# Linear-attention feature scores: one float32 product of 32 rows in place of three float16 products

## The diff under test

The high and low parts of the features, the four functions that make them (two on ScalarE, two on GpSimd), their buffers and their semaphores go. The float32 key features get a ring of four blocks in place of one buffer. The feature scores read the float32 features directly, one matmul for each head and side where there were three.

```diff
-                        kf32 = sb("kf32", [P, GROUPS, P], F32, scope)
-                        kf_high = sb("kf_high", [P, RING, GROUPS, P], F16, scope)
-                        kf_low = sb("kf_low", [P, RING, GROUPS, P], F16, scope)
+                        kf32 = sb("kf32", [P, RING, GROUPS, P], F32, scope)
...
-                                    nc.gpsimd.tensor_tensor(kf_low[:, n % RING, :, :], kf32[:, :, :],
-                                                            kf_high[:, n % RING, :, :], ALU.subtract).then_inc(kf_low_ready, 1)
...
-                                    nc.gpsimd.tensor_tensor(qf_low[:, n % 2, :, :], qf32[:, n % 2, :, :],
-                                                            qf_high[:, n % 2, :, :], ALU.subtract).then_inc(qf_low_ready, 1)
...
                                 def feature_scores(n, g):
                                     if g == 0:
-                                        pe.wait_ge(qf_low_ready, n + 1)
-                                        pe.wait_ge(kf_low_ready, n + 1)
+                                        pe.wait_ge(qf32_ready, n + 1)
+                                        pe.wait_ge(kf32_ready, n + 1)
...
-                                    parts = ((kf_high, qf_high), (kf_high, qf_low), (kf_low, qf_high))
                                     last_side = sides(n)[-1]
                                     for side in sides(n):
                                         at = (n - side) % RING
                                         for gi in range(GS):
-                                            for i, (kf, qf) in enumerate(parts):
-                                                for bank, of, group, r in heads_of(g):
-                                                    if of == gi:
-                                                        m = nc.tensor.matmul(
-                                                            dst[:, bank, (2 * gi + side) * P:(2 * gi + side + 1) * P],
-                                                            kf[strip(r), at, group, :], qf[strip(r), n % 2, group, :],
-                                                            start=(side == 0 and gi == 0 and i == 0),
-                                                            stop=(side == last_side and gi == GS - 1 and i == 2))
+                                            for bank, of, group, r in heads_of(g):
+                                                if of == gi:
+                                                    m = nc.tensor.matmul(
+                                                        dst[:, bank, (2 * gi + side) * P:(2 * gi + side + 1) * P],
+                                                        kf32[strip(r), at, group, :], qf32[strip(r), n % 2, group, :],
+                                                        start=(side == 0 and gi == 0),
+                                                        stop=(side == last_side and gi == GS - 1))
                                     m.then_inc(f_product, 1)
...
-                                    nc.scalar.activation(kf_high[:, n % RING, :, :], kf32[:, :, :], ACT.Copy)\
-                                        .then_inc(kf_high_ready, 1)
...
-                                    nc.scalar.activation(qf_high[:, n % 2, :, :], qf32[:, n % 2, :, :], ACT.Copy)\
-                                        .then_inc(qf_high_ready, 1)
```

More of the change, by code:

```diff
@@ L1367, in attention_blocks @@
                         scaled_eps = sb("scaled_eps", [P, 1], F32, scope)
-                        kf32 = sb("kf32", [P, GROUPS, P], F32, scope)
-                        kf_high = sb("kf_high", [P, RING, GROUPS, P], F16, scope)
-                        kf_low = sb("kf_low", [P, RING, GROUPS, P], F16, scope)
+                        kf32 = sb("kf32", [P, RING, GROUPS, P], F32, scope)
                         kf_tok = sb("kf_tok", [P, 3, HEADS * STRIP], F32, scope)
                         qf32 = sb("qf32", [P, 2, GROUPS, P], F32, scope)
-                        qf_parts = [sb(f"qf_{part}", [P, 2, GROUPS, P], F16, scope) for part in ("high", "low")]
-                        qf_high, qf_low = qf_parts
                         neg_max = sb("neg_max", [P, GROUPS, PER_G], BF16, scope)
@@ L1412, in attention_blocks @@
                         log_loaded = S("log_loaded")
-                        kf_exp_ready, kf32_ready, kf_high_ready, kf_low_ready = S("kf_exp_ready"), S("kf32_ready"), S("kf_high_ready"), S("kf_low_ready")
+                        kf_exp_ready, kf32_ready = S("kf_exp_ready"), S("kf32_ready")
                         turned, qf32_ready, kf_tok_ready = S("turned"), S("qf32_ready"), S("kf_tok_ready")
-                        qf_high_ready, qf_low_ready = S("qf_high_ready"), S("qf_low_ready")
                         qs_product, qs_max = S("qs_product"), S("qs_max")
@@ L1455, in shift_features @@
                                                             ALU.subtract).then_inc(qf_shifted, 1)
-                                def low_features(n):
-                                    pool.wait_ge(qf_high_ready, n + 1)
-                                    wait(pool, f_product, GROUPS * (n - 1))
-                                    nc.gpsimd.tensor_tensor(qf_low[:, n % 2, :, :], qf32[:, n % 2, :, :],
-                                                            qf_high[:, n % 2, :, :], ALU.subtract).then_inc(qf_low_ready, 1)
                                 def output_bias(n):
@@ L1470, in _ @@
                                 nc.gpsimd.memset(v_ext[:, :, :, DH:DH + 1], 1.0).then_inc(cleared, 1)
-                                low_key_features(0)
                                 for n in range(NBLK):
@@ L1475, in _ @@
                                     shift_features(n)
-                                    low_features(n)
-                                    low_key_features(n + 1)
                             @block.sync
@@ L1534, in turn_features @@
                                     for g in range(GROUPS):
-                                        m = nc.tensor.transpose(dst[:, 1, g * P:(g + 1) * P], kf32[:, g, :], ident[:, :])
+                                        m = nc.tensor.transpose(dst[:, 1, g * P:(g + 1) * P], kf32[:, n % RING, g, :], ident[:, :])
                                     m.then_inc(turned, 1)
@@ L1798, in key_exponentials @@
                                         act.wait_ge(cleared, 1)
-                                    wait(act, kf_low_ready, n)
-                                    wait(act, turned, n)
-                                    nc.scalar.activation(kf32[:, :, :], log_blk[:, :, :], ACT.Identity,
+                                    wait(act, f_product, GROUPS * (n - 2))
+                                    wait(act, turned, n - 3)
+                                    nc.scalar.activation(kf32[:, n % RING, :, :], log_blk[:, :, :], ACT.Identity,
                                                          bias=scaled_eps[:, 0:1], scale=FSCALE).then_inc(kf32_ready, 1)
[L1805 to L1809, removed]
-                                    nc.scalar.activation(kf_high[:, n % RING, :, :], kf32[:, :, :], ACT.Copy)\
-                                        .then_inc(kf_high_ready, 1)
                                 def feature_exponentials(n):
@@ L1820, in turned_features @@
                                     wait(act, state_read, read_until(n - 2))
-                                    wait(act, qf_low_ready, n - 1)
+                                    wait(act, f_product, GROUPS * (n - 1))
                                     nc.scalar.activation(flat(qf32[:, n % 2, :, :]), dst[:, 0, :], ACT.Copy)\
@@ L1825, in turned_features @@
                                     nc.scalar.activation(kf_tok[:, n % 3, :], dst[:, 1, :], ACT.Copy).then_inc(kf_tok_ready, 1)
-                                def high_features(n):
-                                    act.wait_ge(qf32_ready, n + 1)
-                                    wait(act, f_product, GROUPS * (n - 1))
-                                    nc.scalar.activation(qf_high[:, n % 2, :, :], qf32[:, n % 2, :, :], ACT.Copy)\
-                                        .then_inc(qf_high_ready, 1)
                                 def context_turned(n, pair):
@@ L1871, in _ @@
                                 key_exponentials(0)
-                                high_key_features(0)
                                 for s in range(NBLK + 1):
@@ L1890, in _ @@
                                     if now:
-                                        high_features(s)
                                         lift(s)
@@ L1896, in _ @@
                                         key_exponentials(s + 1)
-                                        high_key_features(s + 1)
                                 context_turned(LAST, TURN_PAIR)
```

## The program it belongs to

```python
x = x + 0.5 * _L0_ffn_ref(_layernorm(x), ...)
x = x + _L0_attn_ref(_layernorm(x), ...)
x = x + 0.5 * _L0_ffn_ref(_layernorm(x), ...)
...
# in _L0_attn_ref; q_prime and k_prime are exp(log_feat - stab) + EPS, 24 features a head
q_prime, q_ls = _sb_features(q, proj, is_query=True)
k_prime, k_ls = _sb_features(k, proj, is_query=False)
global_out = jnp.einsum('bhlm,bhlmd->bhld', q_prime, kv)      # kv: running sum of k_prime x v
mask = _local_mask(l)                                          # keys j with i-128 <= j <= i
g_scores = jnp.einsum('bhmd,bhnd->bhmn', q_prime, k_prime) * SCALE + mask
global_qk = jnp.where(g_scores <= 0, 0.0, g_scores)
l_scores = jnp.einsum('bhmd,bhnd->bhmn', q, k) * SCALE + mask
...
out = jnp.einsum('bhmn,bhnd->bhmd', local_score, v) + global_out * g_prime_scale
```

## Baseline

| what | value |
| --- | --- |
| time, median of 3 runs | 1219.29 us (1214.42 to 1219.40) |
| the profiled execution's own time | 1217.39 us |
| span of the profiled execution | 1215.7 us |
| mean granted TensorE clock | 0.935 |
| TensorE (PE) matmuls busy | 1045.2 us, 86% of the span |
| VectorE (DVE) busy | 732.8 us, 60% |
| ScalarE (ACT) busy | 665.6 us, 55% |
| GpSimd (POOL) busy | 172.6 us, 14% |

### Profiler output for the unedited kernel

One profiled execution on the slowest core, in us unless ns is written; L12 is line 12 of the kernel. 1 busy time (PEld: TensorE's weight loads), 2 busy tenths in 40 slices (PEclk: granted clock), 3 DMA queues, 4 the chain that ended last, 5 costly groups with the idle time before them and its releaser, 6 DMA issues. The chain is left out here.

```text
span 1215.7 us, 39623 instructions
## 1 busy us (share of the span) xinstructions
PE 1045.2 (86%) x17006; PEld 684.3 (56%) x17006; DVE 732.8 (60%) x1694; ACT 665.6 (55%) x1316; POOL 172.6 (14%) x193
## 2 busy tenths in 40 slices
PE   4999973676785999999999999999999997799983
PEld 3454431333343677777777767777777775454441
DVE  6386897334334565656565656565656563258586
ACT  4676865333333545454545454545464543686787
POOL 2100000222222121212121221212121210000000
PEclk9999985888886899999999999999999999899987
DMA  6000000324243111111111111101111100000011
GB/s 215 1 1 1 1 1 1 130 104 153 102 161 109 38 34 39 34 38 34 35 37 36 37 45 26 48 25 47 25 47 25 47 4 2 1 1 1 18 53 69
DMA packets 87005, 55.47 MB, mean 46 GB/s; under 512 B 54704, under 2 KB 79280, under 8 KB 85680
## 3 DMA queue, kind: packets, MB, share of 16 engines
q1 hardware_dynamic: 86832, 52.95, 14.5%
HBM read 27.50 MB, written 25.17 MB: 43 GB/s over the span
## 5 line engine op out<-in xcount | busy, mean ns | idle before, releaser
L1961 DVE TENSOR_TENSOR feats<-pair,gmask 128x1024 f32<-128x1024 f32 x120 | 147.0, 1225 | 147.0 <-PE pair L1627 147.0
L1845 ACT ACTIVATE probs<-pair 128x1024 f32<-128x1024 f32 x120 | 122.0, 1017 | 159.4 <-PE pair L1703 158.5
L1941 DVE TENSOR_REDUCE neg_max<-pair 128x4 bf16<-128x640 f32 (+1 forms) x128 | 103.8, 811 | 49.7 <-PE pair L1579 39.6
L360 PE MATMUL ffn_ps<-ffn_act,packed 128*128 128x512 f32 x192 | 100.5, 648 | 0.0
L1460 POOL TENSOR_TENSOR qf_low<-qf,qf_high 128x512 f16<-128x512 f32 x32 | 37.3, 1165 | 391.4 <-ACT qf_high L1830 391.4
L322 PE MATMUL ffn_ps<-xn_ch,packed 128*128 128x512 f32 x192 | 92.6, 606 | 0.0
L1627 PE MATMUL pair<-qf_high,kf_high 32*128 32x128 f16 x992 | 90.3, 215 | 1.7 <-DVE v_ext L1912 0.5
L1627 PE MATMUL pair<-qf_high,kf_low 32*128 32x128 f16 x992 | 89.9, 215 | 0.0
L1627 PE MATMUL pair<-qf_low,kf_high 32*128 32x128 f16 x992 | 89.9, 215 | 0.0
L1654 PE MATMUL ps_local<-probs,v_ext 128*32 128x128 f32 x1984 | 68.8, 279 | 8.7 <-ACT probs L1845 7.9
L1003 POOL TENSOR_TENSOR qk_split<-ffn_yz,qk_split 128x1024 f16<-128x1024 f32 x16 | 34.0, 2122 | 290.6 <-ACT qk_split L1169 290.6
(11 more groups left out here) (255 smaller groups left out, 2509.2 us busy)
## 6 DMA issues: line engine op xcount, KB each, us to landing
log_blk<-log_k SPq DMA_DIRECT2D x32, 256.0 KB, 3.0
x_tok<-L_attn_x_dram SPq DMA_DIRECT2D x8, 512.0 KB, 8.4
k_strips<-qk_split SPq DMA_DIRECT2D x32, 128.0 KB, 3.0
q_strips_high<-qk_split SPq DMA_DIRECT2D x32, 128.0 KB, 2.3
q_strips_low<-qk_split SPq DMA_DIRECT2D x32, 128.0 KB, 2.3
log_k<-ffn_yz SPq DMA_DIRECT2D x4, 1024.0 KB, 3.9
log_k<-ffn_y_next SPq DMA_DIRECT2D x4, 1024.0 KB, 3.9
k_mix<-k_strips SPq DMA_DIRECT2D x32, 128.0 KB, 2.9
```

The lines of the kernel that those rows point to most:

```text
L360: nc.tensor.matmul(ps2[:, :], w2[:, k, :], act1[:, k, :], start=(k == 0), stop=(k == MCH - 1)).then_inc(l2_done, 1)
L1845: nc.scalar.activation(probs[:, g, :, :, :].rearrange("p h s q -> p (h s q)"), src.rearrange("p h s q -> p (h s q)"), ACT.Exp)\
L1941: nc.vector.tensor_reduce(neg_max[:, GS * half:GS * (half + 1), ROWS * rows:ROWS * (rows + 1)] .rearrange("p g b -> p b g"), pairs[Q_PAIR[ ...
L1961: m = nc.vector.tensor_tensor(feats[:, g, :, :, :].rearrange("p h s q -> p h (s q)"), src.rearrange("p h s q -> p h (s q)"), flat(gmask[:, ...
```

## A guess before measuring

The prediction took TensorE to bound the kernel; items growing 1.64 us a block, less about 0.3 us of filled waiting, net 1.34 us a block, 41 us in all, gave 1260 us, range 1238 to 1292.

## Measured

Change in run time: +2.4%.

| | before | after |
| --- | --- | --- |
| time, median | 1219.35 us (4 runs) | 1248.78 us (1243.91 to 1250.87, 4 runs) |
| span of the profiled execution | 1215.7 us | 1246.3 us |
| mean granted TensorE clock | 0.935 | 0.931 |

The ratio after to before is 1.0242, 95% interval 1.0218 to 1.0266: 29.4 us slower. The forecast was 1260 us, range 1238 to 1292.

What follows compares the result with a forecast made beforehand.

Steps and rivals of the forecast that it cites:

- nearly free already: The float16 splits on ScalarE and GpSimd, busy 103.32 and 37.95 of 200 us, cost almost no time beside TensorE's 188.64.
- their removal buys little: Taking the splits off ScalarE and GpSimd gains little; the product's own cost on TensorE decides the change.
- The price of 274 ns for a pair of float32 matmuls: Feature scores on TensorE: 253 ns from the state product plus some 20 ns, so 1.09 us an item of 4 pairs.
- the added 20 ns: Float32 feature product: some 20 ns more a pair, for a stationary tile of 128 columns in place of 32.
- the growth of an item: Feature scores on TensorE: each of 124 full items grows by 0.41 us, 1.64 us a block.
- The sum: Attention blocks: 1.64 us growth less about 0.3 us of waiting, net 1.34 us a block, 41 us in all.
- The slack: After each block's fourth item TensorE stands about 0.3 us waiting for probabilities; the longer item fills that.
- The rival that would have made it faster: Float32 pairs need two column streams, near 110 ns: item 0.44 us, time about 1190 us; chance of faster 0.06.
- the slower one: Weight loads show fully between products: a pair nears 350 ns, time 1295 us; no chance of its own given.

## Afterwards

### Why the prediction was right

An item is the feature scores of four heads, measured from its own start to the start of the product behind it; a block of 128 tokens has four of them. Its matmuls run in pairs, one in each of two strips of 32 rows, and a float32 matmul stands in the profile as two records.

**The main cause of the measured outcome:** the float32 product takes more of TensorE, the engine that bounds the attention blocks, than the three float16 products it replaces: 1.09 us against 0.76 us for an item of four heads, 124 items; woven with another product, 1.03 us against 0.76 us. Exchanging the product alone, with all splits left in place, took 1245.8 us; the full change took 1248.8 us; the kernel before, 1219.4 us. Lengthening the item with float16 products instead (five in place of three) slowed the kernel as well, to 1260.0 us.

**That the splits were "nearly free already", and that "their removal buys little": right.** With the splits removed and three float16 products left (of constants, the same work on TensorE) the kernel took 1218.05 us, a ratio of 1.0001 with an interval of 0.9986 to 1.0015. TensorE's three waits for ScalarE in each block did not shrink either (33.1 us over the kernel as its weight loader has them, 33.7 us before), because two of them end with an exponential that starts only when TensorE's own key scores end, and the third with one that starts behind other work of ScalarE which the change keeps.

**The price of 274 ns for a pair of float32 matmuls: right as an average, 272 ns measured.** It was worked out from another float32 product of 32 rows and 128 columns in the same trace (253 ns a round), plus 20 ns for a wider stationary tile. Inside the item a pair takes 223 ns, where a float16 pair takes 56 ns; the other 0.20 us of an item stand at its two ends. The Trainium skill says in "FP8 and Floating Point Precision", section "TensorE Precision Notes", that true float32 takes four passes through the array. By that the four passes alone would be 4 x 56 = 224 ns, an estimate; the 223 ns inside the item agree with it.

**The reason given for the added 20 ns, the wider load, is not shown.** Against that other float32 product the item is longer mainly at its start: 0.21 us from the first pair of records to the second, where the other has 0.13 us from its first round to the second. The first load of a wide tile may stand there, but no run changed the tile's width. Halving the number of loads left the item at 1.08 us, because 128 columns alone need 108 ns a record; doubling them made it 1.92 us, because a record takes 112 ns even with 64 columns. Here each of the two strips got its next float32 load after 112 ns, close to that, and its next float16 load after 56 ns, half of it; the measurement decides.

**The term that was mis-sized is the growth of an item.** The sum took 0.41 us an item, 1.64 us a block, less 0.3 us of standing time after the fourth item: 1.34 us a block, 41 us in all. The kernel lost 29.4 us, and a usual block 0.82 us. The 0.41 us set a float32 price that holds the step to the next product (1.09 us) against a float16 price that leaves it out (0.68 us). Measured alike, the float16 item is 0.76 us, and the four items of a block grew by 0.27 to 0.33 us, 1.21 us together.

**The slack was mis-sized too, but its two errors nearly cancelled, and that is luck.** TensorE waited for probabilities at three places of a block, not at one. The wait after the fourth item was 0.3 us, as the sum had it; the other two were 0.26 us each, and the longer items filled all three: 0.83 us. Against that, new waits came up. The product with the masked feature scores starts 0.31 us later, because the fourth item ends later and VectorE masks its scores later, and the second item starts 0.14 us later behind the key scores (for what, was not traced). Growth 1.21 us, less 0.83 us filled, plus 0.45 us of new waits, is 0.83 us a block; measured 0.82 us. So waits gave back 0.39 us a block on balance, where the sum had 0.3 us. Five float16 products bear this out: their four items grew by 1.81 us and the block by 1.41 us, 0.40 us less.

Over the blocks this made 24.4 us. The other 6 us between the two profiled executions stand before and after them, where the granted clock was also lower (0.63 against 0.72 on the way into the blocks, 0.89 against 0.91 behind them); the sum had no term for that, and the runs of the changed kernel themselves spread over 7 us.

**The rival that would have made it faster** (float32 pairs in two streams, 110 ns) did not occur: the float32 item took 1.08 to 1.09 us with 128 columns to a load and with 256, about 270 ns a pair. Nor did the slower one, weight loads that show fully between products at 350 ns a pair (its sum gives about 1299 us, not the 1295 us that was written): loads and columns overlap, and a pair took 272 ns.

### What to carry to other kernels

Price a matmul by the distance between starts in order of time, up to the start of the product behind it and on both sides of a comparison, not by the group's busy time: the three float16 groups showed 90 us each and took one group's time together, so that their sum of 270 us made the 143.7 us of the float32 product look like a gain. Here three float16 products of split operands beat one float32 product, because TensorE was the bound and the splits ran on engines that waited anyway. When the bounding engine grows or shrinks in a software pipeline, look for every wait of it, not only the one beside the change, and for those that the longer work will make: here three waits took up 0.83 us of a growth of 1.21 us a block, and two new ones gave 0.45 us back. Size them by the distance between starts as well: the weight loader's waits for the probabilities added up to 33.7 us, TensorE's own in the same view to 16.8 us, and what the longer items filled was 0.83 us a block, about 26 us over 31 blocks.

### What the runs showed that was not expected

- Cutting the moving side of a float32 matmul from 128 to 64 columns nearly doubled the item (1.09 to 1.92 us) though the columns in all stayed the same: pairs of float32 records, each with its load, follow each other at 112 ns with 64 columns as with 128, where the float16 pairs (two loads and two matmuls) went by at 56 ns.
- In that run the granted clock fell from 1.00 to 0.50 (1.2 GHz) while TensorE worked without a gap; it fell inside an item of these 64-column matmuls, which took 3.25 us in place of 1.92 us. Most blocks at the full clock took 24.43 us, those with the clock low for 6.8 us or more 27.4 to 30.3 us.
- Halving the float32 loads left the item at 1.08 us. Inside an item a float32 pair takes 223 ns, four float16 pairs' time, and about 0.20 us more stand at the item's ends; why the first step of an item is 0.21 us in place of 0.11 us no run here says.
